# ScalarE copies a turned strip of the attention's output one slot earlier, ahead of the exponentials

**Trace summary.** One profiled execution on the slowest core, in us unless ns is written; L12 is line 12 of the kernel. 1 busy time (PEld: TensorE's weight loads), 2 busy tenths in 40 slices (PEclk: granted clock), 3 DMA queues, 4 the chain that ended last, 5 costly groups with the idle time before them and its releaser, 6 DMA issues.

```text
span 116.9 us, 3985 instructions; the slowest of 8 cores (116.5 to 116.9 us)
## 1 busy us (share of the span) xinstructions
PE 104.6 (89%) x1613; PEld 85.4 (73%) x1613; DVE 73.0 (62%) x181; ACT 64.4 (55%) x133; POOL 44.1 (38%) x53
## 2 busy tenths in 40 slices
PE   6999999797899985999979999799995999899980
PEld 6898767587688864867867887476984789579960
DVE  0445660635769769364855669696855678976870
ACT  0163859276653653667475669609064443795851
POOL 7009499503030456211203059021305005767840
PEclk9999999999999999999999999999999999999998
DMA  3752001424420033000331043203020000000033
GB/s 80 172 126 87 0 6 42 138 58 93 112 61 6 13 97 101 0 6 0 89 109 39 22 115 106 51 7 92 13 80 0 0 11 0 0 0 8 0 135 135
DMA packets 10164, 6.45 MB, mean 55 GB/s; under 512 B 1337, under 2 KB 9913, under 8 KB 10146
## 3 DMA queue, kind: packets, MB, share of 16 engines
q1 hardware_dynamic: 10002, 6.00, 19.1%
q10 hardware_dynamic: 144, 0.20, 0.6%
HBM read 1.36 MB, written 0.79 MB: 18 GB/s over the span
## 4 chain that ended last, share of the span: by engine, by line
PE 68%; ACT 9%; DVE 8%; issue 6%; DMA 4%; DVEq 2%; SPq 1%; POOL 0%; ACTq 0%
PE qt_ps L467 8%; PE v_ps L478 8%; PE pt_ps L615 6%; PE scan_ps L601 5%; PE op_ps L526 5%; PE op_ps L502 5%; PE score_ps L457 5%; PE job_ps L547 5%; PE pt_ps L489 4%; DMA v_sb<-v_tok 4%; PE score_ps L601 4%; PE qt_ps L601 2%; PE scan_ps L547 2%; ACT v_tok L746 2%; PE qt_ps L512 2%
## 5 line engine op out<-in xcount | busy, mean ns | idle before, releaser
L1131 POOL TENSOR_TENSOR probs<-probs,mx 128x480 f32<-128x480 f32 (+1 forms) x17 | 16.0, 943 | 49.2 <-DVE mx L903 49.2
L897 DVE TENSOR_TENSOR probs<-score_ps,fixed_in 128x480 f32<-128x480 f32 (+1 forms) x17 | 10.6, 623 | 9.4 <-PE score_ps L457 9.4
L737 ACT ACTIVATE q_sb<-qt_ps 128x256 f32<-128x256 f32 x16 | 6.2, 387 | 16.4 <-PE qt_ps L467 16.4
L467 PE MATMUL qt_ps<-xp,weights 99*128 99x128 f32 x64 | 12.0, 310 | 2.5 <-ACT ot_sb L761 2.5
L478 PE MATMUL v_ps<-weights,xw 99*120 99x256 f32 (+1 forms) x48 | 12.5, 384 | 0.1
L746 ACT ACTIVATE v_tok<-v_ps 120x512 f32<-120x512 f32 (+1 forms) x12 | 7.1, 595 | 9.1 <-PE v_ps L478 6.5
L467 PEld LDWEIGHTS qt_ps<-xp,weights 99*128 99x128 f32 x64 | 9.0, 189 | 4.3 <-ACT ot_sb L761 3.1
L502 PE MATMUL op_ps<-v_sb,pt_sb 128*32 128x66 f32 x480 | 10.1, 223 | 1.5 <-issue 0.8
L903 DVE TENSOR_REDUCE mx<-probs 128x8 f32<-128x480 f32 (+1 forms) x17 | 10.6, 622 | 0.5
L502 PEld LDWEIGHTS op_ps<-v_sb,pt_sb 128*32 128x32 f32 x480 | 7.7, 108 | 4.4 <-issue 3.5
L457 PE MATMUL score_ps<-k_bd,q_sb 64*32 64x120 f32 x512 | 10.6, 270 | 0.0
(11 more groups left out here) (138 smaller groups left out, 211.7 us busy)
## 6 DMA issues: line engine op xcount, KB each, us to landing
v_sb<-v_tok SPq DMA_DIRECT2D x24, 123.8 KB, 2.6
out<-by_token SPq DMA_DIRECT2D x4, 192.0 KB, 2.0
v_sb<-v_tok SPq DMA_DIRECT2D x8, 82.5 KB
by_token<-in_x SPq DMA_DIRECT2D x1, 384.0 KB, 3.8
v_sb<-v_tok SPq DMA_DIRECT2D x8, 41.2 KB
weights<-in_weights SPq DMA_DIRECT2D x1, 297.0 KB
by_token<-in_x ACTq DMA_DIRECT2D x1, 192.0 KB, 3.2
by_token<-in_x SPq DMA_DIRECT2D x1, 192.0 KB, 3.9
```

What stands on the lines that cost most here:

```text
L467: done = nc.tensor.matmul(dst, wq[:, P * hg:P * hg + P], src, start=True, stop=True)
L897: nc.vector.tensor_tensor(by_bank(probs[:, s % 2, heads_of(g), 0:NK], g), scores_of(g), by_bank(mask[:, heads_of(g)], g), ALU.add)\
L1131: nc.gpsimd.tensor_tensor(scores, scores, mx[:, s % 2, heads_of(g)].unsqueeze(2).broadcast_to(list(scores.shape)), ALU.subtract)\
```

**Starting point.**

| | us |
|---|---|
| time, median of 3 runs | 118.69 (118.54 to 118.75) |
| the profiled execution's own time | 118.46 |
| its span | 116.9 |
| TensorE busy | 104.6 (89%) |
| VectorE busy | 73.0 (62%) |
| ScalarE busy | 64.4 (55%) |
| GpSimd busy | 44.1 (38%) |

**Task.**

```python
x = x + local_attention(group_norm(x))   # 8 heads of depth 32, each pixel attends to its 3x3 neighbours
x = x + scans(group_norm(x))             # h = h @ A + Bv * x_t, along rows, columns and both diagonals
# local attention:
q = einsum('bxyc,chd->bxyhd', x, Wq) + bq
k = einsum('bxykc,chd->bxykhd', kv_in, Wk) + bk    # kv_in: the 9 neighbours and their offsets
v = einsum('bxykc,chd->bxykhd', kv_in, Wv) + bv
attn = softmax(einsum('bxyhd,bxykhd->bxyhk', q, k) * scale)
o = einsum('bxyhk,bxykhd->bxyhd', attn, v)
out = einsum('bxyhd,hdc->bxyc', o, Wo) + bo
```

**Modification.** In each slot from 2 to 14, ScalarE copies the turned strip s - 2 right behind the transposed probabilities' copy (and a late key drain, where there is one) and ahead of the exponentials of strip s. Before, the same copy stood in the next slot, behind those exponentials, a drain of the input's transpose and the windows, where a slot has them. The copies of strips 13, 14 and 15 stay where they were, after the slots. In slot 12 the second half of the first image's scan inputs moves from the slot's start to behind the probabilities' copy. No instruction is added or removed, and the other engines' programs are the same.

```diff
             for s in range(SLOTS):
                 for g in groups_at(s):
                     windows(g)
-                if s >= 3:
-                    ot_copy(s - 3)
                 if s == SCAN_FROM:
                     scan_inputs(0, 0, HALF)
-                    scan_inputs(0, HALF, H)
                 for m in pairs_at(s)[:-1]:
                     v_copy(m)
                 if s + 1 < SLOTS:
@@ -856,7 +853,11 @@
                     v_copy(m)
                 if s >= 1:
                     pt_copy(s - 1)
+                if s == SCAN_FROM:
+                    scan_inputs(0, HALF, H)
                 job_slot(s, "late")
+                if 2 <= s < LAST:
+                    ot_copy(s - 2)
                 for g in halves(s):
                     exps(s, g)
                 if s == SCAN_FROM + 1:
```

**Predicted.** TensorE was taken as the bound through the sixteen slots, busy 89% of the span. The sum was 118.7 - 2.5 (waits removed) + 0.5 (given back in slot 15) = 116.7 us, range 115.9 to 118.0 us.

**Effect.** Change in run time: -2.5%.

The kernel takes 115.72 us (115.64 to 115.79, 4 runs), the one before 118.68 us (118.54 to 118.75, 4 runs). The ratio is 0.9752, 95% interval 0.9735 to 0.9769. In eleven runs of the kernel before, made beside the first four experiments, the median was 118.55 us (two more, at 121.39 and 121.55 us, fell in a slower state, with one core over 3 us longer than the rest, and are left out). The profiled spans of the two kernels differ by 2.7 us on the slowest core and by 2.8 us in the mean.

What follows compares the result with a forecast made beforehand.

Steps and rivals of the forecast that it cites:

- What held TensorE: Query matmuls wait for the turned strip's bank, its copy stuck behind ScalarE's other work: 2.5 us, longest wait 1.3 us.
- What the other waits were made of: The three waits besides the longest: a gather, a drain or the exponentials stand between turn and copy.
- The size of what is removed: Query matmuls: all 2.5 us of idle in four waits comes off TensorE's path.
- What is given back in slot 15: Last slot: exponentials behind the turn end near 87.3 us, after transposes began before; about 0.5 us lost, perhaps less.
- The exponentials in the other slots: Most slots: exponentials have two microseconds and more before TensorE transposes them, so being later loses nothing.
- The scan input's move: Slot 12: moving half the scan input is neutral, since VectorE's own half ends later.
- The other side: Every slot: ScalarE idles before the turn, holding query and value copies; VectorE holds slots around 7; about 119.3 us.

Runs made afterwards that it cites:

- the first four experiments: Against the kernel after: slot 14's copy put back, 115.72 us; every copy behind exponentials, 115.93; slot 6's copy behind windows, 116.96. Against the kernel before: scan move alone, 118.59.

**Why the forecast was right in kind and too small.**

**What held TensorE: right, and the main cause of the gain.** The forecast said that the query matmuls wait for the bank with the turned strip because ScalarE stands in front of other work, a gather above all. The gain, 2.8 us by the mean spans and 2.96 by the times, is the end of those waits. TensorE's idle time before the query matmuls was 2.5 us and is 0.0, with the same 104.6 us of matmul work. Putting one copy of the thirteen back behind its window gather brought 1.29 us of idle back, and the kernel took 116.96 us in place of 115.72. In the kernel before, the turn was done at 43.64 us, ScalarE sat idle for 1.44 us in front of the gather until 45.18, and the copy, which could have run, came behind it at 45.70. The Trainium skill has ScalarE's queue as strictly first in, first out (TensorE: Matmul & The Clock Gate, section "Architectural detail: the array is 16× 32×32, not 1× 128×128"). This trace agrees.

**What the other waits were made of: right.** The forecast named gathers, a drain and the exponentials. With the copies behind the exponentials but still ahead of the next slot's windows the kernel took 115.93 us, and one wait of 0.3 us was left. So passing the windows and the drain is worth about 2.6 us, passing the exponentials a quarter of a microsecond.

**The size of what is removed: the first term that was too small.** The forecast took off 2.5 us, the idle time of four waits on the core of the page. By the starts of the scores on core 0, TensorE came to slot 15, the last, 2.84 us earlier. The four slots shortened by 0.52, 0.42, 1.34 and 0.31. The last three are 0.05 to 0.07 us more than the idle time that the trace of before gives for them, the first 0.06 less. A fifth slot, slot 10, shortened by 0.24. On three cores where the transfer of the values landed in time, the kernel before shows the same kind of wait there, 0.18 or 0.19 us, and a slot of 5.47 us; two of them took 5.21 and 5.22 us after. On the core of the page a late transfer (0.60 us of idle) covered it. On core 0 the weight loads of the weighted values waited 0.36 us for the transfer, which covered it as well, so there the 0.24 took the earlier copy and an earlier landing together.

**What is given back in slot 15: the step that failed most.** The forecast said that the exponentials, now behind the turn, would make the transposes of slot 15 late by about 0.5 us and that this comes out at the end. The delay was as computed, 0.51 us, but only 0.09 us of it reached the projection. That waits for VectorE's division, which has the masks and maxima of the last scores ahead of it; TensorE's wait for it shrank from 1.32 to 0.91 us. With slot 14's copy alone put back behind the exponentials the delay was gone and the time was the same 115.72 us. The forecast had named this cover ("perhaps less") and not priced it, though the trace of before had it: the weighted values ended at 88.01 us and VectorE came to their division at 88.50, where in the kernel after it followed them by 0.07. That leaves 0.42 us free. TensorE's idle time of 1.32 us at the projection is not the size of the cover, as 0.91 of it is the time of the reciprocal and the product, and stayed. With another 1.23 us of ScalarE's work put ahead of those exponentials, TensorE began the transposes 1.13 us later, the wait at the projection was still 0.91 us, and cores at full clock took 1.16 us more.

Neither of the two terms alone takes the sum out of the stated range: 118.7 - 2.84 + 0.5 is 116.4 us and 118.7 - 2.5 + 0.1 is 116.3. Both erred the same way, and together they bring the sum to the lower edge of the range, 115.9 us.

**The exponentials in the other slots: right.** The forecast gave them two microseconds and more before their transposes in most slots. In the kernel after, on the core of its page, it is 2.1 to 3.6 us for seven of the strips 2 to 13 and 1.1 to 1.7 us for the other five. TensorE waited for the exponentials only in slot 15.

**The scan input's move: right.** The change also moves half of the scan's input in slot 12, and the forecast called that neutral. Alone it gave 118.59 against 118.55 us. Why it is neutral no run tests.

**The other side did not come.** The forecast's way to a slower kernel was ScalarE idling before the turn in every slot and holding queries and value copies. ScalarE's idle time before the copy did rise, from 3.5 to 5.2 us in all, but the waits of TensorE's weight loads for the query and value copies stayed at the 0.2 and 0.4 us of before. VectorE did not hold the slots around 7 either: slot 7 shortened by 1.34 us.

**The sum with the measured terms.** From 118.68, 2.84 less and 0.09 more make 115.93 us, against 115.72 measured. Against the kernel before beside the experiments (118.55) they make 115.80. The last 0.1 to 0.2 us are of the size of the scatter between runs (115.64 to 115.79 after, 118.21 to 118.86 before), and the mean spans differ by 116.64 - 113.85 = 2.79 us, where the terms give 2.75.

**What to carry to other kernels.**

In an engine that works in order, put a copy that frees a bank for the busiest engine ahead of anything that may wait for a third engine, even when it seems to have a whole slot of time: here one copy behind one gather cost 1.3 us. Price what you delay at the place where it meets a slower branch: a delay is free up to the time by which its product lay ready before it was taken, and at full price beyond it. Here that was 0.42 us. The busiest engine's own idle time behind that place, 1.32 us, would have promised three times as much. And read the waits on more than one core, as a late transfer on one of them can cover a wait that the others pay.

**What the runs showed of the hardware that was not expected.**

The clock of TensorE fell in the middle of the kernel when one wait grew. In the kernel after, TensorE sits idle for 0.45 us before the transposes of slot 15 and 0.91 before the projection, and all 32 core spans had a mean clock of 0.99 or more. In the kernel with 1.23 us more of ScalarE's work ahead of the exponentials of slot 14 (118.76 us) the first of these waits was 1.58 us, and 35 of 80 core spans had a lower mean clock, 0.965 to 0.985. Two stretches of that kernel: bounds in us and length, busy time of TensorE, its weight loads, VectorE, ScalarE and GpSimd, then granted clock, DMA share and GB/s, on core 0:

```profile
83.00:86.00 3.00, 1.42 (x49) 1.00 (x52) 1.69 (x5) 2.04 (x4) 1.09 (x2) 1.00 0.00 1
86.00:90.00 4.00, 3.06 (x91) 2.35 (x82) 1.57 (x6) 2.16 (x6) 0.54 (x3) 1.00 0.02 4
```

and on core 6:

```profile
83.00:86.00 3.00, 1.42 (x53) 1.00 (x57) 1.63 (x5) 2.10 (x4) 1.16 (x3) 1.00 0.00 0
86.00:90.00 4.00, 3.09 (x64) 2.62 (x58) 0.92 (x3) 1.67 (x5) 0.48 (x3) 0.66 0.02 4
```

Both cores ran the same 1.42 us of matmuls in the 3 us before; then one kept the full 2.4 GHz and the other had a mean of 0.66, a part of the stretch at 1.2 GHz, with four projection matmuls in 1.14 us instead of 0.65. In the profiled run cores 1, 3 and 7 fell in the same stretch (0.61, 0.60 and 0.66). It cost the cores concerned about 1.5 us (116.50 against 115.01), and as some core had it in every run, it set the time. The Trainium skill (TensorE: Matmul & The Clock Gate, Part 1) says that the monitor that gates this clock by TensorE's activity runs freely and is not reset when a kernel starts; by that, which core falls would be a matter of where the idle time lies for it. That fits cores that differ while doing the same work, but no run here tests it. So a wait of a bottleneck engine can cost more than its own length: here a first wait of 1.58 us with a second of 0.91 behind it did on 35 of 80 core spans, and the same pair with 0.45 us first did on none of 32.
